# Two residual additions of a graph network: from VectorE to accumulating transfers issued by GpSimd

**Profile.** How to read it: one execution, slowest core, us unless ns; L and a number is a source line. 1 busy time by engine, 2 the same in 40 slices (tenths; PEclk the granted TensorE clock), 3 DMA queues, 4 the chain that set the end, 5 groups by cost and what they waited for, 6 DMA issues and landing times. The chain is left out here.

```text
span 7745.1 us, 121466 instructions
## 1 busy us (share of the span) xinstructions
PE 5092.9 (66%) x24388; PEld 4204.7 (54%) x24389; DVE 3761.2 (49%) x6999; ACT 2098.6 (27%) x5799; POOL 4830.5 (62%) x5002
## 2 busy tenths in 40 slices
PE   5654555477767677777555556976777776677776
PEld 1211111166666666665333335976677665667766
DVE  9988888622222222228566675363223228323422
ACT  6700000011222111225455553152112114222322
POOL 5557777577776777775677773006753770675476
PEclk8767676655555555558777676565557559556655
DMA  0011111111122111114211111131124115112422
GB/s 21 0 31 40 44 40 40 36 27 27 41 53 51 27 27 27 27 27 159 67 38 38 37 38 45 38 111 49 27 80 153 27 27 175 46 27 67 116 52 52
DMA packets 350854, 397.51 MB, mean 51 GB/s; under 512 B 160304, under 2 KB 168240, under 8 KB 350448
## 3 DMA queue, kind: packets, MB, share of 16 engines
q1 hardware_dynamic: 186064, 238.95, 9.6%
q0 software_dynamic: 150528, 131.36, 9.2%
q10 hardware_dynamic: 14112, 25.70, 0.9%
HBM read 211.57 MB, written 182.44 MB: 51 GB/s over the span
## 5 line engine op out<-in xcount | busy, mean ns | idle before, releaser
L775 PE MATMUL PS<-work 128*128 x14112 | 3110.9, 422 | 1214.5 <-DVEq L759 1214.5
L775 PEld LDWEIGHTS PS<-work 128*128 128x128 f32 x14112 | 3039.5, 332 | 1290.0 <-issue 1290.0
L750 DVE TENSOR_TENSOR work<-iota,PS 128x1024 f32<-128x1024 f16 x882 | 1076.8, 1221 | 3239.4 <-issue 1448.9
L727 POOL DMA_INDIRECT work<-t_g,work x1568 | 1480.1, 944 | 553.7 <-issue 477.1
L727 POOL DMA_INDIRECT work<-t_y,work x784 | 740.0, 944 | 911.5 <-DMA work<-idx_d 673.2
L727 POOL DMA_INDIRECT work<-t_s,work x784 | 740.1, 944 | 598.1 <-DMA work<-idx_s 359.8
L942 PE MATMUL PS<-vmix,work 128*128 128x192 bf16 (+1 forms) x2352 | 496.4, 373 | 357.7 <-ACT work L965 352.5
L555 PE MATMUL PS<-work,upper 128*128 128x392 f16 x782 | 348.9, 446 | 494.6 <-DVE work L420 487.7
L555 PEld LDWEIGHTS PS<-work,upper 128*128 128x128 f16 x782 | 79.0, 101 | 871.7 <-DVE work L420 871.7
L1385 PE MATMUL PS<-w_sb,work 128*128 128x128 f32 x3528 | 463.1, 285 | 82.5 <-ACT work L1446 70.9
L942 PEld LDWEIGHTS PS<-vmix,work 128*128 128x128 bf16 x2352 | 279.2, 131 | 434.8 <-ACT work L965 387.1
(11 more groups left out here) (193 smaller groups left out, 4988.3 us busy)
## 6 DMA issues: line engine op xcount, KB each, us to landing
work<-r SPq DMA_DIRECT2D x196, 256.0 KB, 2.9
r<-work SPq DMA_DIRECT2D x147, 256.0 KB, 2.8
work<-t_g,work POOLq DMA_INDIRECT x1568
t_y<-work SPq DMA_DIRECT2D x98, 256.0 KB, 2.1
t_s<-work SPq DMA_DIRECT2D x98, 256.0 KB, 2.3
work<-in_x SPq DMA_DIRECT2D x49, 256.0 KB
t_g<-work SPq DMA_DIRECT2D x49, 256.0 KB, 2.0
t_g<-work ACTq DMA_DIRECT2D x49, 256.0 KB
```

The source lines that it names most:

```text
L727: e.indirect_dma_start(out=rows[:, (k * BT + u) * D:(k * BT + u + 1) * D], out_offset=None, in_=q.table, in_offset=bass.IndirectOffsetOnAx ...
L750: nc.vector.tensor_tensor(onehot[w].rearrange("p (u k) -> p u k", u=GS), iota16[:, 0:P].unsqueeze(1).to_broadcast([P, GS, P]), key_bank(q) ...
L775: ins = nc.tensor.matmul(PS[:, ds(at[GS + u], D)], onehot[w][:, u * P:(u + 1) * P], rows[:, ds(at[u], D)], start=False, stop=True, skip_gr ...
```

**Old kernel.**

- median of 3 runs: 7743.92 us (7742.94 to 7747.1)
- the profiled execution, its own time: 7746.9 us
- its span in the profile: 7745.1 us
- busy PE / DVE / ACT / POOL: 66% / 49% / 27% / 62%
- phase 5, start of its first and last centring of a chunk (line 1290): 6407.3 and 6603.3 us

**Task.**

```python
edge_index = jnp.stack([src, dst])
h = jnp.maximum(_layernorm(x, axis=-1), 0.0)
x = x + _L0_gnn_ref(h, edge_index, 3)
h = jnp.maximum(_layernorm(x, axis=-1), 0.0)
x = x + _L1_gnn_ref(h, src, dst, edge_attr_8, ...)
h = jnp.maximum(_layernorm(x, axis=-1), 0.0)
x = x + _L2_gnn_ref(h, edge_index, W0, eps0, W1, eps1, Wm)
h = jnp.maximum(_layernorm(x, axis=-1), 0.0)
x = x + _L3_gnn_ref(h, edge_index, W1, b1, W2, b2)
```

**Patch.** The residual is no longer loaded into `A0`. GpSimd issues a transfer for each chunk that reads the residual from DRAM and adds it onto the chunk of `acc`, eight steps ahead, with at most four of them under way. VectorE waits for that transfer and starts with the sum over features. In phase 5 the normalised sum is read from `acc`, `r_5` is stored from `acc`, and the product that overwrites the chunk waits for that store. Phases 3, 4 and 6 stay as they are.

```diff
-        sums_stored, loaded, stored1 = (
-            [sem(f"{n}_{r}") for r in range(4)] for n in ("sums_stored", "loaded", "stored1"))
+        sums_stored, loaded, stored1, added = (
+            [sem(f"{n}_{r}") for r in range(4)] for n in ("sums_stored", "loaded", "stored1", "added"))
...
         def dense_sync(e, ph):
...
-                if ph.load is not None and exists(a.n):
+                if ph.load is not None and not ph.norm and exists(a.n):
                     if not first_ones(a.n, 4):
-                        if ph.norm:
-                            e.wait_ge(centered, ph.ln0 + a.n - 3)
-                        else:
-                            e.wait_ge(v2_done, ph.v0 + a.n - 3)
+                        e.wait_ge(v2_done, ph.v0 + a.n - 3)
                         e.sem_inc(issuing, 1)
                     e.dma_start(A0[a.r], chunk_of(per_partition(ph.load), a.n)).then_inc(loaded[a.r], 16)
...
-                        e.dma_start(chunk_of(per_partition(ph.store1), a.n), O1[a.r]).then_inc(stored1[a.r], 16)
+                        e.dma_start(chunk_of(per_partition(ph.store1), a.n), chunk_of(acc, a.n)).then_inc(stored1[a.r], 16)
...
         def dense_vector(e, ph):
...
                 here = chunk_of(acc, n)
-                if ph.k == 2:
-                    e.wait_ge(loaded[c.r], ph.l0[c.r] + 16 * (c.j + 1))
-                    link(v.tensor_tensor(here, here, A0[c.r], ALU.add))
-                    e.sem_inc(issuing, 1)
-                if ph.k == 5:
-                    e.wait_ge(loaded[c.r], ph.l0[c.r] + 16 * (c.j + 1))
-                    if not first_ones(n, 4):
-                        e.wait_ge(stored1[c.r], ph.s1[c.r] + 16 * c.j)
-                    here = O1[c.r]
-                    link(v.tensor_tensor(here, chunk_of(acc, n), A0[c.r], ALU.add))
+                if ph.load is not None:
+                    e.wait_ge(added[c.r], ph.a0[c.r] + 16 * (c.j + 1))
                 link(v.tensor_reduce(mean, c3(here), AX.X, ALU.add))
...
                     own = MULT[c.h][1]
+                    if ph.k == 5:
+                        e.wait_ge(stored1[c.r], ph.s1[c.r] + 16 * (c.j + 1))
+                        e.sem_inc(issuing, 1)
...
         def dense_gpsimd(e, ph):
 
-            if ph.k != 2:
+            if not (ph.norm and ph.load is not None):
                 return
             T = ph.turn_at
+
+            def add_residual(c):
+
+                if not first_ones(c.n, 4):
+                    e.wait_ge(added[c.r], ph.a0[c.r] + 16 * c.j)
+                    e.sem_inc(issuing, 1)
+                e.dma_start(chunk_of(acc, c.n), chunk_of(per_partition(ph.load), c.n), accum_op=ALU.add).then_inc(added[c.r], 16)
...
             def step(c):
-                if exists(c.plus(T + 1).n):
+                if exists(c.plus(8).n):
+                    add_residual(c.plus(8))
+                if ph.k == 2 and exists(c.plus(T + 1).n):
                     take_root(c.plus(T + 1))
```

More of the change, by code:

```diff
@@ L1203, in build_program @@
         tally = {"norm": CHUNKS, "prods": 0, "links": 0, "vec": 0, "act": 0, "xin": 0}
-        ring_tally = {"load": [0] * 4, "store1": [0] * 4, "store2": [0] * 2}
+        ring_tally = {"load": [0] * 4, "add": [0] * 4, "store1": [0] * 4, "store2": [0] * 2}
         def plan(ph):
@@ L1211, in plan @@
                 tally[name] += CHUNKS * int(times)
-            ph.l0, ph.s1, ph.s2 = (list(ring_tally[n]) for n in ("load", "store1", "store2"))
+            ph.l0, ph.a0, ph.s1, ph.s2 = (list(ring_tally[n]) for n in ("load", "add", "store1", "store2"))
             for r in range(4):
-                ring_tally["load"][r] += 16 * (ph.load is not None) * ((CHUNKS + 3 - r) // 4)
+                ring_tally["add" if ph.norm else "load"][r] += 16 * (ph.load is not None) * ((CHUNKS + 3 - r) // 4)
                 ring_tally["store1"][r] += 16 * (ph.store1 is not None) * ((CHUNKS + 3 - r) // 4)
@@ L1481, in build_program @@
         phases = {
-            2: plan(Phase(2, load=r_0, store2=(t_a, t_c), norm=True, products=("w1a", "w1b"), links=2, act=True)),
+            2: plan(Phase(2, load=r_0, store2=(t_a, t_c), norm=True, products=("w1a", "w1b"), links=1, act=True)),
             3: plan(Phase(3, store1=r_3, store2=(t_y0,), norm=True, products=("g0",), links=1, act=True)),
             4: plan(Phase(4, load=r_3, store2=(t_y1, r_4), products=("g1", "gm"), vec=True, act=True)),
-            5: plan(Phase(5, load=r_4, store1=r_5, store2=(t_s1,), norm=True, products=("s1a", "s1x"), links=2, vec=True,
+            5: plan(Phase(5, load=r_4, store1=r_5, store2=(t_s1,), norm=True, products=("s1a", "s1x"), links=1, vec=True,
                           act=True)),
```

**Estimate beforehand.** VectorE was taken to set the pace in phases 2 and 5. Savings of 25 and 32 us, less 4 us for the first chunks, gave 53 us, so 7691 us, range 7672 to 7765.

**After the run.** New time over old: 0.9959, so close to no change.

The changed kernel takes 7713.32 us (median of 5 runs, 7710.72 to 7717.37) against 7745.62 us before (7742.94 to 7749.97): ratio 0.9959, 95% interval 0.9948 to 0.9970, 32 us less. The profiled execution took 7717.37 us, its span 7715.6 us.

What follows compares the result with a forecast made beforehand.

Steps and rivals of the forecast that it cites:

- VectorE sets the pace of both phases, so its additions lie on the path: Phases 2 and 5: VectorE, busy 93% and 96%, loses 49 instructions in each; at most 67 us can go.
- 25 us from phase 2, stopped by TensorE's busy time or by GpSimd with about 3.4 us per chunk: Phase 2: 25 of at most 33.6 us saved, as TensorE is busy 87% and GpSimd needs about 3.4 us.
- 32 us from phase 5, because GpSimd is idle and TensorE busy 67%: Phase 5: 32 of at most 33.4 us saved, since neither GpSimd nor TensorE was expected to stop it.
- An addition that holds the engines two and a half times 0.75 us still fits, four may be under way: Accumulating transfers, both phases: even at two and a half times about 0.75 us each, they fit in 3.4 us.
- 2 us more at the first chunk of each phase: Start of phases 2 and 5: waiting for a transfer GpSimd issues costs perhaps 2 us more each time.
- Slower, if the accumulation is too slow (7830 us): Phases 2 and 5: transfers pass one chunk in 5 us, 98 periods grow by 0.9 us; chance of slower 0.21.

**Why the prediction held in direction and missed in size.**

The main cause: the change takes one 0.68 us instruction per chunk off VectorE, which set the pace in phases 2 and 5, and in both a ring of waits (a closed circle in which each step needs the one before) through TensorE and ScalarE takes the pace over after about half of that saving. With the one wait that closes the ring taken out, phase 2 took 158.4 us in place of 178.4 us, and phase 5, its additions paced, 161.7 us in place of 175.1 us. The change brought 32 us where 53 were forecast (7691 us; 7713.32 us measured, inside the range of 7672 to 7765 us).

- *VectorE sets the pace of both phases, so its additions lie on the path: right.* With an instruction of the same size put back and the accumulating transfers kept, the kernel took 7763.83 us against 7753.19 us of the kernel before: the whole gain was gone.
- *25 us from phase 2, stopped by TensorE's busy time or by GpSimd with about 3.4 us per chunk: the limit was misread.* The phase gave 17.7 us (196.1 to 178.4). What stopped it is the ring products, pair product, tanh, products of the next chunk, 3.82 us a turn through the phase. It stood in the trace before the change: 3.76 us from a chunk's bias matmul to the end of the next chunk's tanh, against a period of 4.1 us. With the products made from the transposed chunk, so that they no longer wait for the tanh, and the same instructions on every engine, the phase took 158.4 us and the kernel 7693.10 us. GpSimd's issue was well sized, 0.94 us against 0.97 us, but GpSimd held nothing back: with the same work on it the phase ran 20 us faster.
- *32 us from phase 5, because GpSimd is idle and TensorE busy 67%: the step that failed most.* The phase gave 17.0 us (196.0 to 179.0). A busy share says nothing of a ring: normalising on VectorE, transpose, copy on ScalarE, products, scaled product on VectorE, and then VectorE's centring and variance up to the normalising two chunks on took 7.40 us for two chunks, whatever the shares. Such a turn serves two chunks and, before the change, had one addition in it; an estimate from these numbers puts it at 7.40 + 0.68 = 8.08 us then, just under the 8.17 us of two periods (2 x 196.0 / 48), so without the addition it could give back about 0.34 us per chunk and not 0.68 us. With GpSimd's additions held to four chunks ahead of the centring, phase 5 took 175.1 us; with the scaled product also freed from TensorE, 161.7 us. So, taken in this order, about 4 us went to the transfers and 13 us to the ring, and 196.0 - 161.7 = 34 us is the full worth of 49 instructions, which the forecast had nearly all of.
- *An addition that holds the engines two and a half times 0.75 us still fits, four may be under way: right for the mean, wrong for the bursts.* An addition holds them 1.90 us; no row stood behind the two and a half times, so that it came out there is luck. In phase 2 GpSimd's own root paces it, and making it a plain copy (0.93 us) left the phase at 178.4 us. In phase 5 nothing paced it: additions followed each other every 2.0 us with four under way, the engines were full, and the stores that the next eviction waits for landed in 7.1 us in place of 2.1 us. Holding the additions back, so that each was issued only when the chunk four before it was centred, brought them to 2.4 us. The Trainium skill, "DMA: Bandwidth & Descriptors", section "SWDGE vs HWDGE vs iDMA", says that GpSimd's and SyncE's transfers feed different queues inside each DMA engine, served in turn; the trace agrees in that stores on SyncE's queue landed late (7.1 us) while additions were under way on GpSimd's; the turns themselves it does not show.
- *2 us more at the first chunk of each phase: right.* VectorE's waits for the residual, nearly all at the first chunk, grew from 10.6 to 13.1 us and from 9.5 to 12.0 us.
- *Slower, if the accumulation is too slow (7830 us): did not come,* since the engines pass an addition every 2.0 us and not every 5 us. The Trainium skill, "DMA: Bandwidth & Descriptors", section "Rules for kernel authors", has an accumulating transfer read its destination and write it later; that fits the 1.90 us against 0.93 us of the plain copy, though no run separates the reading from the adding.

Open: why three untouched stretches were 8 to 10 us slower each in the kernel with plain copies; why phase 5 took 204.7 us, 8.7 us more than before, when VectorE's instruction was put back; and which engine would stop phase 2 next after its ring (VectorE, TensorE, GpSimd and the transfers all stood at about 95% or more once it was freed).

**What to carry to other kernels.**

When an instruction comes off the engine that sets the pace, look for the next ring of waits, not for the next busiest engine: add up one turn through all engines, for each chunk or pair of chunks, in the trace before the change; here rings of 3.8 and 3.7 us lay under a period of 4.1 us and took half of the saving. Work handed to an idle engine needs a wait that holds it to the pace of those who use its results, or, as in phase 5 here, it issues as fast as it can and delays transfers that others wait for (stores landed in 7.1 us in place of 2.1 us). A transfer that accumulates is worth pricing apart from a plain one: here it held the DMA engines 1.90 us against 0.93 us.

**What the runs showed of the hardware that was not expected.**

A 256 KB transfer from DRAM onto SBUF, issued by GpSimd, held the 16 engines 1.90 us when it accumulated and 0.93 us when it copied, and landed in 4.3 and 3.0 us (medians, phase 2). A bias matmul of 0.39 us in the trace shortened TensorE's turn by only 0.13 us when it was taken out. A TensorE wait for a store that had landed long before made phase 5 6.8 us longer in one trace (175.1 to 181.9 us), though the same wait was taken off VectorE.
